# SAGE weights prepared, and three rows of SAGE products begun, in the propagation stage of a graph network

**Trace summary.** The page is one execution under the profiler, slowest core; times in us unless marked ns, Lnnn a source line. Parts: engine busy times, 40 slices in busy tenths (PEclk is TensorE's granted clock), DMA queues, the critical chain, the costliest instruction groups (busy, mean ns, idle before and its releaser), DMA issues. The chain is left out here.

```text
span 2310.1 us, 59707 instructions
## 1 busy us (share of the span) xinstructions
PE 1977.4 (86%) x23672; PEld 1881.4 (81%) x23672; DVE 1708.2 (74%) x4726; ACT 938.1 (41%) x1397; POOL 1319.5 (57%) x1025
## 2 busy tenths in 40 slices
PE   5295549999999999999979758989999967999982
PEld 4142228999999999999979758989999957999981
DVE  8997997555555555555664569978999866999977
ACT  0295550000000000000013345649999815999963
POOL 0380008877777778877600005437777766777774
PEclk9996559999999999999989879989999977999995
DMA  3398002223223222232200047934545432545532
GB/s 144 95 384 304 1 1 26 23 23 33 23 23 31 25 23 23 23 30 26 23 15 2 1 163 285 344 103 131 156 148 174 137 117 52 170 139 168 162 115 70
DMA packets 150877, 227.46 MB, mean 98 GB/s; under 512 B 87857, under 2 KB 110033, under 8 KB 147314
## 3 DMA queue, kind: packets, MB, share of 16 engines
q1 hardware_dynamic: 68978, 186.03, 22.3%
q0 software_dynamic: 74688, 28.51, 13.0%
q10 hardware_dynamic: 6976, 9.75, 1.4%
HBM read 123.37 MB, written 100.84 MB: 97 GB/s over the span
## 5 line engine op out<-in xcount | busy, mean ns | idle before, releaser
L670 PE MATMUL ps<-parts,at 128*128 128x192 f16 x11250 | 944.8, 247 | 20.5 <-DVE parts L769 10.5
L670 PEld LDWEIGHTS ps<-parts,at 128*128 128x128 f16 x11250 | 936.2, 98 | 23.5 <-issue 19.3
L712 POOL DMA_INDIRECT weight_matrix<-w,place x392 | 611.9, 1561 | 174.8 <-issue 94.6
L1894 PE MATMUL ps<-yparts,source_onehots_c 128*128 128x192 f16 x7000 | 613.9, 248 | 18.7 <-ACT picked_pairs_c L1694 7.6
L1654 POOL DMA_INDIRECT messages_c<-y_table,srci_sb x504 | 507.1, 1006 | 195.3 <-issue 148.4
L1894 PEld LDWEIGHTS ps<-yparts,source_onehots_c 128*128 128x128 f16 x7000 | 579.2, 99 | 22.7 <-issue 12.6
L740 ACT ACTIVATE ea_limbs<-ea_in,ea_scale 128x392 f16<-128x392 f32 x32 | 19.9, 621 | 739.3 <-DMA ea_in<-in_eaT 731.1
L798 DVE SCALAR_TENSOR_TENSOR t<-ps,coef,g 128x96 f32<-128x96 f32 x400 | 126.5, 316 | 244.9 <-PE ps L670 242.7
L1762 DVE TENSOR_SCALAR source_onehots_c<-sources_spread,shift 128x1280 f16<-128x1280 f16 x512 | 289.9, 574 | 11.4 <-PE ps L1894 11.0
L1682 ACT ACTIVATE source_gaps_c<-sources_spread,unshift 128x1280 f16<-128x1280 f16 x188 | 255.9, 1361 | 46.5 <-DVE source_onehots_c L1762 37.1
L1821 DVE SCALAR_TENSOR_TENSOR messages_c<-messages_c,brk 128x96 f32<-128x96 f32 x784 | 251.5, 321 | 17.3
(11 more groups left out here) (394 smaller groups left out, 1844.2 us busy)
## 6 DMA issues: line engine op xcount, KB each, us to landing
weight_matrix<-blank SPq DMA_DIRECT2D x27, 1600.0 KB, 19.8
weights<-weight_matrix SPq DMA_DIRECT2D x25, 1728.0 KB, 8.8
run_max<-messages_c SPq DMA_DIRECT2D x28, 960.0 KB, 4.2
edge_limbs<-ea_limbs SPq DMA_DIRECT2D x128, 98.0 KB
edge_attributes_a<-edge_limbs SPq DMA_DIRECT2D x14, 896.0 KB
edge_attributes_b<-edge_limbs SPq DMA_DIRECT2D x14, 896.0 KB
run_max<-messages_c SPq DMA_DIRECT2D x28, 384.0 KB
sources_spread<-sources_by_tile ACTq DMA_DIRECT2D x26, 320.0 KB
```

The costliest lines, as they stand in the source:

```text
L670: mm = nc.tensor.matmul(m.ps[:, bank, 0:2 * D], m.at[:, s, blk * P:(blk + 1) * P], parts[:, s, :], start=(s == 0), stop=(s == NB - 1))
L712: nc.gpsimd.indirect_dma_start(cells, bass.IndirectOffsetOnAxis(m.place[:, t:t + 1], 0), m.w[:, t:t + 1], None, compute_op=ALU.add).then_i ...
L1894: return nc.tensor.matmul(m.ps[:, i // 2, at:at + 2 * D], hot[:, b, i * P:(i + 1) * P], parts[:, b, :], start=(b == 0 and i % 2 == 0), sto ...
```

**Starting point.**

| what | value |
|---|---|
| time, median of 3 (lowest to highest) | 2308.65 us (2308.46 to 2308.68) |
| profiled execution: its own time | 2311.88 us |
| profiled execution: span | 2310.1 us |
| TensorE busy | 1977.4 us, 86% of the span |
| VectorE busy | 1708.2 us, 74% |
| ScalarE busy | 938.1 us, 41% |
| GpSimd busy | 1319.5 us, 57% |
| mean granted TensorE clock | 0.92 of full speed |

**Computes.**

```python
for _ in range(16):                                   # layer 0: propagation
    h = 0.9 * segment_sum(norm * h[row], col) + 0.1 * x
x = layernorm(x + h)
for i in range(2):                                    # layer 1: SAGE, on x
    h_self = x @ W1[i] + b1[i]
    h_nb   = x @ W0[i] + b0[i]
    agg = segment_sum(h_nb[src], dst)
    x = concatenate([h_self, agg], -1) @ W2[i] + b2[i]
    x = x / std(x, ddof=1)
x = layernorm(x_before + x)
# layers 2 and 3: weighted sum of neighbours, two edge convolutions with a segment maximum
```

**Change tried.** The SAGE weights' loads, their four transposes, the spread of two biases and the eight products of weights go from `sage` to the end of `appnp`. The bias spread goes from VectorE to ScalarE; the copy out of PSUM that ends the folding stays on VectorE, now as the first work of `sage`. The weight tiles lie in `m.place` and `m.w`, which the scatters read before, so the loads wait for the scatters. After its last propagation row TensorE computes blocks 0 to 19 of the sums of SAGE rows 0 to 2 in banks 0 to 2; `sage` adds blocks 20 to 24.

```diff
+BEGUN, KNOWN = 3, 20
-def count_product(nc, m, parts, blk, bank, before=None):
-    for s in range(NB):
+def count_product(nc, m, parts, blk, bank, before=None, blocks=range(NB)):
+    for s in blocks:
...
 def appnp(nc, m, d):
...
         @b.sync
...
             store(ECN - 1)
+            for q in range(PARTS):
+                sp.wait_ge(scat[q], 16 * (SPLIT[q + 1] - SPLIT[q]))
+            for l in range(2):
+                sp.dma_start(sw.w[l][:, 0, :], d.W1[l]).then_inc(wl, 16)
...
             sp.wait_ge(eouts, 16 * LIMBS * ECN)
+            sp.wait_ge(wl, 12 * 16)
+            sp.wait_ge(prod, STEPS * NB)
+            for l in range(2):
+                sp.dma_start(sw.b2[:, l, :], d.b2[l:l + 1, :].to_broadcast([P, D])).then_inc(b2l, 16)
+            sp.wait_ge(b2l, 2 * 16)
...
         @b.scalar
...
+                if g == NEND - 2:
+                    a.wait_ge(prod, STEPS * NB)
+                    a.wait_ge(wturned, 1)
+                    nc.scalar.activation(sw.wT[:], m.ps[0:D, 6, 0:4 * D], ACT.Copy).then_inc(wtc, 1)
+                    for l in range(2):
+                        for s in range(2):
+                            nc.scalar.activation(sw.brep[:, l, s, :], m.ones[0:D, :], ACT.Copy,
+                                                 scale=sw.b01[:, l, s:s + 1]).then_inc(spread, 1)
...
         @b.tensor
...
+            pe.wait_ge(wl, 12 * 16)
+            for l in range(2):
+                for s in range(2):
+                    at = (2 * l + s) * D
+                    tr = nc.tensor.transpose(m.ps[0:D, 6, at:at + D], sw.w[l][:, s, :], m.ident[0:D, 0:D])
+            tr.then_inc(wturned, 1)
+            pe.wait_ge(taken, STEPS * NB + BEGUN)
+            for i in range(BEGUN):
+                known = (lambda s: pe.wait_ge(lows, s // ENDS + 1) if s % ENDS == 0 else None) if i == 0 else None
+                mm = count_product(nc, m, parts[:, 0], i, i, known, range(KNOWN))
+            mm.then_inc(begun, 1)
+            pe.wait_ge(wtc, 1)
+            pe.wait_ge(spread, 4)
+            for l in range(2):
+                for s in range(2):
+                    at = (2 * l + s) * D
+                    nc.tensor.matmul(m.ps[0:D, 7, at:at + D], sw.wT[:, (2 * l + s) * D:(2 * l + s + 1) * D], sw.w[l][:, 2 + s, :],
+                                     start=True, stop=True)
+                    mm = nc.tensor.matmul(m.ps[:, 5, at:at + D], sw.brep[:, l, s, :], sw.w[l][:, 2 + s, :],
+                                          start=True, stop=True)
+            mm.then_inc(wprod, 1)
+            pe.wait_ge(begun, 1)
+            pe.wait_ge(wprod, 1)
 def sage(nc, m, d):
...
         @b.vector
...
-            spread_biases()
+            fold_weights()
...
-                    if n == 1:
-                        fold_weights()
...
         @b.tensor
...
-                        count_product(nc, m, m.parts[:, 0], i, n % 3, parts_made).then_inc(prod, 1)
-                    if n == 0:
-                        pe.wait_ge(wl, 14 * 16)
...
-                    if n == 1:
-                        pe.wait_ge(wtc, 1)
-                        pe.wait_ge(spread, 4)
...
+                        left = range(KNOWN if n < BEGUN else 0, NB)
+                        count_product(nc, m, m.parts[:, 0], i, n % 3, parts_made, left).then_inc(prod, 1)
```

More of the change, by code:

```diff
@@ L672, in count_product, with __init__ @@
     return mm
+class SageWeights:
+    def __init__(self, m, b01):
+        spare = carver(m.parts[:, 1])
+        self.spare, self.b01 = spare, b01
+        four = lambda at: at.rearrange("p (s f) -> p s f", s=4)
+        self.w = [four(m.place[0:D, 0:4 * D].bitcast(F32)), four(m.w[0:D, 0:4 * D])]
+        self.wT = spare("w_turned", [D, 4 * D], F32)
+        self.brep = spare("b_spread", [D, 4 * P], F32).rearrange("p (l s f) -> p l s f", l=2, s=2)
+        self.b2 = spare("sage_b2", [P, 2, D], F32)
 def appnp(nc, m, d):
@@ L694, in appnp @@
         scat = [sem(f"weights_added_{q}") for q in range(PARTS)]
+        wl, wturned, wtc, spread = sem("sage_weights"), sem("w_turned"), sem("wT_copied"), sem("b_spread")
+        b2l, wprod, lows, begun = sem("sage_b2"), sem("w_products"), sem("x_low_parts"), sem("sage_rows_begun")
+        sw = m.sage
         b = c.enter_context(nc.Block())
@@ L732, in _ @@
             store(ECN - 1)
-            sp.wait_ge(eouts, 16 * LIMBS * ECN)
+            for q in range(PARTS):
+                sp.wait_ge(scat[q], 16 * (SPLIT[q + 1] - SPLIT[q]))
+            for l in range(2):
+                sp.dma_start(sw.w[l][:, 0, :], d.W1[l]).then_inc(wl, 16)
+                sp.dma_start(sw.w[l][:, 1, :], d.W0[l]).then_inc(wl, 16)
+                sp.dma_start(sw.w[l][:, 2, :], d.W2[l, 0:D, :]).then_inc(wl, 16)
+                sp.dma_start(sw.w[l][:, 3, :], d.W2[l, D:2 * D, :]).then_inc(wl, 16)
+                sp.dma_start(sw.b01[:, l, 0:1], d.b1[l].rearrange("(f a) -> f a", a=1), allow_slow_non_contiguous=True).then_inc(wl, 16)
+                sp.dma_start(sw.b01[:, l, 1:2], d.b0[l].rearrange("(f a) -> f a", a=1), allow_slow_non_contiguous=True).then_inc(wl, 16)
+            sp.wait_ge(eouts, 16 * LIMBS * ECN)
+            sp.wait_ge(wl, 12 * 16)
[3 more added lines that the diff above has]
+            sp.wait_ge(b2l, 2 * 16)
         @b.scalar
@@ L829, in low_part @@
                 nc.vector.scalar_tensor_tensor(parts[:, 0, blk, D:2 * D], m.x[:, blk, :], XSCALE, parts[:, 0, blk, 0:D],
-                                               ALU.mult, ALU.subtract)
+                                               ALU.mult, ALU.subtract).then_inc(lows, 1)
             for k in range(STEPS // 2 - 1):
@@ L872, in sage @@
         sb = lambda n, s, t: c.enter_context(nc.sbuf_tensor(n, s, t))
[L873 to L877, removed]
+        spare, b2 = m.sage.spare, m.sage.b2
         wnb, wself = spare("w_neighbours", [D, 2, D], F32), spare("w_self", [D, 2, D], F32)
-        bias = m.w[:, 0:4 * D].rearrange("p (l s f) -> p l s f", l=2, s=2)
-        narrow = m.place[:, 0:4 * D].bitcast(F32).rearrange("p (a b f) -> p a b f", a=2, b=2)
+        bias = spare("bias", [P, 4 * D], F32).rearrange("p (l s f) -> p l s f", l=2, s=2)
+        narrow = spare("narrow", [P, 4 * D], F32).rearrange("p (a b f) -> p a b f", a=2, b=2)
         agg, term = narrow[:, 0], narrow[:, 1]
         y, deep = m.y, sb("spread_sq", [P, ENDS, D], F32)
-        xT, aggT = sb("sage_xT", [D, 2, GROUP * P], F32), spare("aggT", [D, 2, P], F32)
+        xT, aggT = sb("sage_xT", [D, 2, GROUP * P], F32), m.place[0:D, 0:2 * P].bitcast(F32).rearrange("p (a f) -> p a f", a=2)
         gmx, gm, ga = sb("gmx1", [P, NEND], F32), sb("gm1", [P, 1], F32), sb("ga1", [P, 1], F32)
         un, scl = sb("un1", [P, 1], F32), sb("scl1", [P, 1], F32)
-        wl, chain, wready = sem("sage_weights"), sem("sage_chain"), sem("weights_ready")
-        wturned, wtc, wprod, spread = sem("w_turned"), sem("wT_copied"), sem("w_products"), sem("b_spread")
+        chain, wready = sem("sage_chain"), sem("weights_ready")
         turned, xcp = sem("x_turned"), sem("xT_copied")
@@ L905, in _ @@
         def _(sp):
[L906 to L914, removed]
             strips = d.mt.rearrange("(o p k c) -> p o k c", p=P, k=MB, c=P)
@@ L978, in _ @@
                         nc.scalar.activation(agg[:, n % 2, :], m.ps[:, n % 3, 0:D], ACT.Copy, scale=back).then_inc(half, 1)
-                    if n == 0:
-                        a.wait_ge(wturned, 1)
-                        nc.scalar.activation(wT[:], m.ps[0:D, 6, 0:4 * D],
-                                             ACT.Copy).then_inc(wtc, 1)
                     if 1 <= i <= NB:
@@ L1026, in _ @@
             do = Chain(v, chain)
[L1028 to L1033, removed]
             def fold_weights():
-                v.wait_ge(wprod, 1)
                 folded = m.ps[0:D, 7, 0:4 * D].rearrange("p (l s f) -> p l s f", l=2, s=2)
@@ L2090, in program @@
             m.parts = with_at.enter_context(nc.sbuf_tensor("parts", [P, 2, NB, 2 * D], F16))
+            m.sage = SageWeights(m, with_at.enter_context(nc.sbuf_tensor("sage_b01", [D, 2, 2], F32)))
             appnp(nc, m, d)
```

**Effect.** Run time went down by 0.51%.

| what | before | after |
|---|---|---|
| time, median (4 runs each) | 2308.56 us | 2297.0 us |
| ratio after to before | | 0.9949 (95% interval 0.9936 to 0.9961) |
| profiled execution: own time, span | 2311.88, 2310.1 us | 2296.62, 2294.9 us |
| mean granted TensorE clock | 0.92 | 0.925 |

The medians are 11.6 us apart; the interval of the ratio, taken of 2308.56 us, is a gain of 9.0 to 14.8 us. So the kernel is faster by about half a per cent, as forecast. The times and ratios in this document are of fast runs, where a kernel was run more than once.

What follows compares the result with a forecast made beforehand. VectorE was taken to bound the seam until the barrier, then TensorE. 14.4 us removed, less 1.3 for hops and 0.8 for the clock, gave 12.3 us gained: 2296.3 us, range 2293.6 to 2300.4.

Steps and rivals of the forecast that it cites:

- the moved work fits into the gap: End of propagation: TensorE begins 60 matmuls near 1182, needs about 5.3 us, and ends all moved work near 1189.5; barrier unmoved.
- The 1.8: Eight weight products in TensorE's gap before the barrier: about 1.8 us, estimated from 0.88 for four f32 turns.
- the loads are hidden under propagation: Weight loads start once SyncE has issued its last stores, at 1163.5, and land near 1173, under propagation.
- The clock term: Gap before SAGE, about 2.7 us left: clock stays full 3 to 4 us; 0.8 us charged for the chance it falls.
- the hops between engines: First SAGE rows, now short: hops from TensorE to ScalarE to VectorE and back show, giving back an estimated 1.3 us.
- the 14.4 us that the prediction counted as removed after the barrier: Start of SAGE: four fifths of three rows 7.8 us, load wait 3.9, turns 0.9, weight products 1.8.
- later stages shift: Stages after the seam should simply shift, so the whole 12.3 us are gained.

**Why the prediction was right, and which step failed.**

Forecast were 2296.3 us and a gain of 12.3 us. Measured were 2297.0 us and 11.6 us in the medians, and 12.2 us in the traces from the SAGE stage's first transposes to the first product of its second layer (88.98 us before, 76.77 after).

The cause of the gain: TensorE was idle for 12.0 us behind the propagation, while VectorE normed the last rows, and after the barrier it waited another 3.9 us for weights whose loads were issued only behind the barrier. The change loads them early into tiles that are free by then, and does SAGE work in the 12 us. With the weights' work (loads, transposes, bias spread, products) moved alone, the kernel took 2300.44 us against 2308.6 and the seam, from the end of propagation to whole SAGE rows, was 7.0 us shorter. The begun rows (20 of the 25 blocks of the first three SAGE rows) on top shortened it by 5.2 us more. With the begun rows moved alone, the kernel took 2310.3 us against 2308.6 (ratio 1.0008, 0.9999 to 1.0018): no gain. TensorE came to the weights sooner and waited for them for 8.4 us instead of 3.9.

- Right: the moved work fits into the gap and leaves the barrier where it was. The 60 begun matmuls took 5.12 us (forecast 5.3), the weight products 1.7 (1.8), and TensorE was done at 1188.8 (1189.5). The 1.8 is right in part by luck: it was priced from four transposes at half clock, and where the same eight products did run at half clock, with the begun rows moved alone, they took 3.1 us. VectorE's last norm ended at 1191.38 against 1191.36.
- Right: the loads are hidden under propagation. Those that TensorE needs were issued from 1163.6 to 1170.2, and the transposes of the weights followed the last propagation product with no wait.
- Failed: the clock. The prediction read that the clock stays full for the first 3 to 4 us of a gap, took the 2.7 us left as mostly safe, and charged 0.8 us. The gap was 3.45 us, as TensorE was done 0.7 us sooner than forecast, and the granted clock fell to half 1.9 us after the last weight product and stayed there until about 1197.5. So the 3 to 4 us, read from a gap behind f16 products, did not hold behind the f32 weight products. With 26 matmuls put into the gap the clock stayed full, and the second layer started 1.6 us sooner after the stage's first transposes (75.14 us against 76.77). The clock term was half of what it cost.
- Failed the other way: the hops between engines. 1.3 us were charged for short rows that no longer hide the way from TensorE to ScalarE to VectorE and back. One wait of 0.21 us shows, and 0.56 us with the clock kept full.
- The two misses nearly cancel: of the 14.4 us that the prediction counted as removed after the barrier, it gave back 0.8 + 1.3 = 2.1, and 1.6 + 0.2 = 1.8 were measured. 14.4 - 1.8 is 12.6, where the traces show 12.55 (to the fourth row) and 12.2 (to the second layer). The sum was better than its parts, which is luck.
- Not contradicted: later stages shift. The gain in the medians (11.6 us) is about the gain at the seam (12.2). In the profiled executions, from the second layer's first product to the end took 1028.9 us before (2310.1 - 1281.18) and 1025.9 after; the experiments' runs, all with those stages unchanged, spread from 1024.5 to 1027.5. So the 15.2 us between the two profiled spans hold about 3 us from the later stages, which no part of the change explains; the profiled execution of the kernel before (2311.88 us) was itself 3.3 us above its median.

On the clock, the Trainium skill (TensorE: Matmul & The Clock Gate, Part 1, "What's actually happening") gives two states, 1.2 and 2.4 GHz, the throttled one being the default that activity releases. These traces agree on the two states: granted 0.50 or 1.00 outside the change-over, with 25 matmuls taking 4.21 us at the one and 2.23 us at the other.

**What to carry to other kernels.**

Work moved ahead of a barrier is worth its time only once the wait behind it has gone too: here the begun rows were worth 5.2 us with the weights already there and nothing without. When work is moved into an idle gap of TensorE, read the granted clock at the far end of the gap by microseconds: what is left of the gap can still let it fall, and 2.3 us of matmuls whose result nothing reads kept it full here, for a gain of 1.6 us by one trace of each. When several terms make up a sum, measure one alone, since two wrong terms can give a right total.

**What the runs showed of the hardware.**

The length of TensorE's idle time did not foretell the fall of its clock. With f16 products as TensorE's last work, the granted clock fell to half 3.5 us after the propagation's last product in the kernel before (1180.2 to 1183.7), 3.6 us after the first SAGE row there (1197.3 to 1200.9, in the wait for the weights), and 3.9 us after the begun rows when only these were moved (1188.0 to 1191.9). With f32 products behind the f16 ones it fell after less idle time: in the changed kernel 1.9 us after the last f32 product and 3.4 us after the last f16 one (1187.25 to 1190.7); with the weights moved alone, 0.2 us after the last f32 product and 4.2 us after the last f16 one (1181.0 to 1185.25); with the weight products ahead of the begun rows, as they ended and 4.0 us after the last f16 product (1180.67 to 1184.7).

Time since the last f16 product does not foretell every fall either: in that last kernel the clock rose near 1188.1 and fell again near 1194.9, only 0.7 us after ten f16 products, which had followed a gap of 1.53 us in TensorE's work. With the begun rows moved alone, 24 of the matmuls between 1203 and 1210 were f32 and 10 were f16; TensorE was busy for 5.25 of the 6 us from 1204, and the clock stayed at half until almost 1216. What sets the moment was not tried apart.
